# Both int8 turns by DMA, and the copy of the turned gated rows on GpSimd, in a conditioned FFN kernel

### What does this kernel compute?

```python
def cond(v, q, W3, b3, W2, b2):
    q_emb = relu(q @ W3 + b3)
    v_sum = jnp.sum(v, axis=1, keepdims=True)
    x = (n * v + v_sum) * q_emb[:, None, :]
    return relu(x @ W2 + b2)

def quant(x):
    s = 127.0 / jnp.clip(jnp.max(jnp.abs(x), axis=-1, keepdims=True), 1e-05, None)
    return jnp.clip(jnp.round(x * s), -128.0, 127.0) / s

def ffn(x, w13, w2, norm_w):
    x1, x3 = split(quant(x) @ w13.T)
    gated = jnp.square(relu(x1)) * x3
    inner = rmsnorm(gated, norm_w, 1e-5)
    return quant(inner) @ w2.T

out = x + ffn(cond(x, cond_1024, ...), w13, w2, norm_w)
```

### Which lines change?

From step 6 on the hidden rows are turned by a DMA transpose that SyncE issues ahead of the one for the gated rows; ScalarE still makes their copy. In the same steps the copy of the turned gated rows goes from ScalarE to the end of GpSimd's step. The gated transpose waits in addition for the copy of two tiles earlier, and the hidden copy for the up products of the tile two before.

```diff
+        turned_hidden = sb("turned_hidden", [P, 2, P], I16)
...
+        HIDDEN_DMA_FROM = LOOP_FROM
...
+        def hidden_by_dma(t):
+            return not isinstance(t.i, int) or t.index >= HIDDEN_DMA_FROM
+
+        def wait_turned_hidden(engine, t):
+            if hidden_by_dma(t):
+                engine.wait_ge(turned_hidden_ready[t.j], (t.i * (UNROLL // 2) + (t.c // 2 + 1) - HIDDEN_DMA_FROM // 2) * 16)
+            else:
+                done(engine, turn_h_ready, t)
...
                     sp.dma_start(out_t[bass.ds(t.index, 1), :, :], y[:, slot(t), :]).then_inc(y_stored[t.j], 16)
+                t = s.ahead(ROUND_AHEAD)
+                if t.live and hidden_by_dma(t):
+                    done(sp, hq_ready, t)
+                    sp.sem_inc(turn_asked, 1)
+                    sp.dma_start_transpose(turned_hidden[:, t.j, :], hq[:, t.j, :].bitcast(I16)).then_inc(turned_hidden_ready[t.j], 16)
                 t = s.ahead(-1)
                 if t.live and by_dma(t):
+                    if not t.before(DMA_FROM + 2):
+                        done(sp, iqT_ready, t.ahead(-2))
+                        sp.sem_inc(turn_asked, 1)
                     done(sp, gq_ready, t)
...
             def leave_turn_by_pool(t):
                 wait_turned(pool, t)
                 done(pool, out_ready, t.ahead(-2))
-                done(pool, iqT_ready, t.ahead(-1))
+                pool.sem_inc(copy_asked, 1)
                 pool.tensor_copy(out=iqT[:, t.j, :, :].rearrange("p (k b) n -> p k b n", b=2),
                                  in_=turned[:, t.j, :, :].rearrange("p k n -> p (k n)").bitcast(I8).rearrange("p (k n b) -> p k b n", k=TURNS, b=2)).then_inc(iqT_ready, 1)
...
                     pool.tensor_tensor(inv2[:, t.q:t.q + 1], steps[:, t.j, 0:1], powers[:, t.j, 1:2], ALU.mult).then_inc(inv2_ready, 1)
                 if s.before(DOWN_BEHIND):
                     scale_x(s.ahead(SCALE_AHEAD))
+                if not s.before(LOOP_FROM) and s.ahead(2).live:
+                    leave_turn_by_pool(s.ahead(-TURN_BEHIND))
...
                 if s.ahead(TURN_AHEAD).live and not filling:
-                    turn_hidden(s.ahead(TURN_AHEAD))
+                    if not hidden_by_dma(s.ahead(TURN_AHEAD)):
+                        turn_hidden(s.ahead(TURN_AHEAD))
...
             def leave_turn_hidden(t):
-                done(act, turn_h_ready, t)
-                act.activation(xqT[:, t.j, :, :], turn_h.bitcast(I8).rearrange("p (n k) -> p k n", k=KD), ACT.Copy).then_inc(xqT_ready, 1)
+                wait_turned_hidden(act, t)
+                done(act, x3_ready, t.ahead(-2))
+                pairs = turned_hidden[:, t.j, :] if hidden_by_dma(t) else turn_h
+                act.activation(xqT[:, t.j, :, :], pairs.bitcast(I8).rearrange("p (n k) -> p k n", k=KD), ACT.Copy).then_inc(xqT_ready, 1)
...
                 if full:
-                    leave_turn(s.ahead(-TURN_BEHIND))
                     if s.ahead(ROUND_AHEAD).live:
                         hidden_normed(s.ahead(ROUND_AHEAD))
```

More of the change, by code:

```diff
@@ L218, in adaln_ffn_kernel @@
         turned_ready = [sem(f"turned_ready{j}") for j in range(2)]
+        turned_hidden_ready = [sem(f"turned_hidden_ready{j}") for j in range(2)]
+        copy_asked = sem("copy_asked")
         turn_asked = sem("turn_asked")
@@ L395, in _, with leave_turn_by_pool @@
                                pattern=[[-1, P]], channel_multiplier=1).then_inc(ident_ready, 1)
+            def leave_turn_by_pool(t):
+                wait_turned(pool, t)
+                done(pool, out_ready, t.ahead(-2))
+                pool.sem_inc(copy_asked, 1)
+                pool.tensor_copy(out=iqT[:, t.j, :, :].rearrange("p (k b) n -> p k b n", b=2),
+                                 in_=turned[:, t.j, :, :].rearrange("p k n -> p (k n)").bitcast(I8).rearrange("p (k n b) -> p k b n", k=TURNS, b=2)).then_inc(iqT_ready, 1)
             def scale_x(t):
@@ L418, in scale_x @@
                                    ALU.add).then_inc(zT_ready, 1)
-            def leave_turn_by_pool(t):
-                wait_turned(pool, t)
-                done(pool, out_ready, t.ahead(-2))
-                done(pool, iqT_ready, t.ahead(-1))
-                pool.tensor_copy(out=iqT[:, t.j, :, :].rearrange("p (k b) n -> p k b n", b=2),
-                                 in_=turned[:, t.j, :, :].rearrange("p k n -> p (k n)").bitcast(I8).rearrange("p (k n b) -> p k b n", k=TURNS, b=2)).then_inc(iqT_ready, 1)
             pool.wait_ge(qemb_ready, 1)
@@ L466, in step @@
                     scale_x(s.ahead(SCALE_AHEAD))
+                if not s.before(LOOP_FROM) and s.ahead(2).live:
+                    leave_turn_by_pool(s.ahead(-TURN_BEHIND))
+                if s.first_is(LOOP_FROM - 1):
+                    done(pool, iqT_ready, s.ahead(-TURN_BEHIND))
             run(pool, step)
@@ L628, in hidden_normed @@
                 scale_known(act, t)
-                done(act, turn_h_ready, t.ahead(-2))
+                if not t.before(2):
+                    wait_turned_hidden(act, t.ahead(-2))
                 act.activation(hq[:, t.j, :], hb[:, t.j, :], ACT.Relu, scale=scale_of(t)).then_inc(hq_ready, 1)
             def leave_turn_hidden(t):
-                done(act, turn_h_ready, t)
-                act.activation(xqT[:, t.j, :, :], turn_h.bitcast(I8).rearrange("p (n k) -> p k n", k=KD), ACT.Copy).then_inc(xqT_ready, 1)
+                wait_turned_hidden(act, t)
+                done(act, x3_ready, t.ahead(-2))
+                pairs = turned_hidden[:, t.j, :] if hidden_by_dma(t) else turn_h
+                act.activation(xqT[:, t.j, :, :], pairs.bitcast(I8).rearrange("p (n k) -> p k n", k=KD), ACT.Copy).then_inc(xqT_ready, 1)
             def leave_turn(t):
```

### Where does the old version spend its time?

One profiled execution on the slowest core, in us unless ns is written; L12 is line 12 of the kernel. 1 busy time (PEld: TensorE's weight loads), 2 busy tenths in 40 slices (PEclk: granted clock), 3 DMA queues, 4 the chain that ended last, 5 costly groups with the idle time before them and its releaser, 6 DMA issues.

```text
span 176.1 us, 4154 instructions
## 1 busy us (share of the span) xinstructions
PE 167.3 (95%) x1055; PEld 154.0 (87%) x1055; DVE 146.8 (83%) x343; ACT 138.0 (78%) x267; POOL 117.4 (67%) x235
## 2 busy tenths in 40 slices
PE   7999987999989999999999999999999999999573
PEld 2578876999989999999999999999999999999573
DVE  1787998989699999998889889888888987788952
ACT  2288978898689888888988888888889888897630
POOL 1579975988747887778767758586767683336630
PEclk9999999999999999999999999999999999999979
DMA  5992210223434434333334333433333332233521
GB/s 148 325 378 80 60 32 4 66 72 115 112 89 112 113 84 126 88 95 105 97 101 112 99 103 112 112 100 99 93 99 89 104 82 67 75 86 86 151 80 60
DMA packets 26637, 18.52 MB, mean 105 GB/s; under 512 B 13313, under 2 KB 25474, under 8 KB 26626
## 3 DMA queue, kind: packets, MB, share of 16 engines
q1 hardware_dynamic: 26626, 18.40, 36.4%
HBM read 11.44 MB, written 4.19 MB: 89 GB/s over the span
## 4 chain that ended last, share of the span: by engine, by line
PE 65%; ACT 3%; DVE 3%; DMA 2%; issue 2%; DVEq 0%; ACTq 0%; SPq 0%
PE ps_x L514 33%; PE ps_out L563 19%; PE ps_h L496 10%; DMA turned<-gq 2%; PE ps_x L563 2%; ACT iqT L641 1%; DVE y L831 1%; PE ps_turn_h L504 1%; DVE gq L819 1%; DVE gq L812 1%; ACT r L681 0%; DVE g L756 0%; ACT rr L684 0%; ACT gg L701 0%; ACT hq L630 0%
## 5 line engine op out<-in xcount | busy, mean ns | idle before, releaser
L514 PE MATMUL ps_x<-w_hi,xqT 128*128 128x352 f32 x256 | 82.7, 325 | 0.7 <-ACT xqT L634 0.7
L514 PE MATMUL ps_x<-w_lo,xqT 128*128 128x352 f32 x256 | 82.0, 322 | 0.0
L514 PEld LDWEIGHTS ps_x<-w_hi,xqT 128*128 128x128 f32 x256 | 48.1, 188 | 1.8 <-ACT xqT L634 1.6
L514 PEld LDWEIGHTS ps_x<-w_lo,xqT 128*128 128x128 f32 x256 | 48.1, 188 | 0.0
L563 PE MATMUL ps_out<-w_hi,iqT 128*128 128x256 f32 x174 | 45.1, 296 | 0.5 <-DVE y L831 0.5
L459 POOL TENSOR_TENSOR powers<-squares,exponents 128x3 f32<-128x3 f32 x32 | 28.3, 883 | 18.0 <-DVE squares L744 15.8
L563 PEld LDWEIGHTS ps_out<-w_hi,iqT 128*128 128x128 f32 x174 | 32.9, 189 | 3.7 <-issue 0.8
L563 PE MATMUL ps_out<-w_lo,iqT 128*128 128x256 f32 x145 | 35.8, 282 | 0.0
L731 DVE SCALAR_TENSOR_TENSOR g<-ps_x,squares,rr 128x704 f32<-128x704 f32 x31 | 29.4, 949 | 7.0 <-ACT rr L684 6.7
L496 PE MATMUL ps_h<-w2c_sb,zT 128*128 128x256 f32 x128 | 34.2, 391 | 0.9 <-DVE squares L783 0.9
L812 DVE SCALAR_TENSOR_TENSOR gq<-g,powers,normw_rows 128x512 int8<-128x512 f32 x64 | 32.9, 554 | 1.9 <-POOL powers L459 1.7
(11 more groups left out here) (80 smaller groups left out, 187.0 us busy)
## 6 DMA issues: line engine op xcount, KB each, us to landing
x_res<-x SPq DMA_DIRECT2D x32, 128.0 KB, 2.2
out<-y SPq DMA_DIRECT2D x32, 128.0 KB, 2.0
xT<-x_turned SPq DMA_DIRECT2D x31, 128.0 KB, 2.3
w_raw<-w SPq DMA_DIRECT2D x4, 352.0 KB, 6.3
w_raw<-w SPq DMA_DIRECT2D x2, 384.0 KB, 6.0
turned<-gq SPq DMA_TRANSPOSE x28, 2.3
normw_rows<-norm_w SPq DMA_DIRECT2D x1, 352.0 KB, 6.3
head_sb<-head SPq DMA_DIRECT2D x1, 321.0 KB, 3.2
```

The source lines that it names most:

```text
L514: last = pe.matmul(ps[:, bank, 0:HB], xqT[:, t.j, k, :], w[:, part, bank, k, :], start=(n == 0), stop=(n == len(parts) - 1))
```

### How long did it take before?

| | before |
|---|---|
| measured time, median of 3 runs | 179.46 us |
| the profiled execution's own time | 177.87 us |
| its span in the trace | 176.1 us |
| TensorE products busy | 167.3 us (95%) |
| VectorE busy | 146.8 us (83%) |
| ScalarE busy | 138.0 us (78%) |
| GpSimd busy | 117.4 us (67%) |
| DMA queue, share of 16 engines | 36.4% |
| chain that ended last | TensorE 65% (ps_x 33%, ps_out 19%, ps_h 10%), ScalarE 3%, VectorE 3%, DMA 2% |

### What did the forecast say?

TensorE was taken to bound the steady loop at 4.84 us a tile; the late copy's chain of waits makes it 5.9, so 24 x 1.06 = 25 us are added: 204.5 us, 198 to 211 in 8 of 10 cases.

### What happened to the run time?

New time over old: 1.152, so slower.

The changed kernel takes 206.18 us (median of 4 runs, 205.25 to 206.28) against 179.19 us before (median of 4). The ratio is 1.152, with a 95% interval of 1.143 to 1.161: slower by 15%. Some executions of a kernel run in a slower state, at a lower granted clock; the ratios here are of the other runs, and where the runs of an experiment spread widely their range is given.

What follows compares the result with a forecast made beforehand.

Steps and rivals of the forecast that it cites:

- The copy comes too late: Steady loop, end of GpSimd's step: iqT is copied behind inv, over 2 us after the down products want it.
- The size: Steady loop: 5.9 us a tile against 4.84, so 24 x 1.06 = 25 us added, about 204.5 us.
- The ring: Steady loop: down products, VectorE's residual ahead of the peak, powers, inv, GpSimd's late copy, products again; 5.9 us a turn.
- The terms of the ring: Products 1.36 us, releasing y about 0.2, y's start to inv's end 3.23, copy 0.96, releasing TensorE about 0.15; 5.9 us.
- Transfers: Steady loop: turned hidden rows asked for most of a period early, gated landing hidden likewise; neither should set the period.
- The way to the other side: GpSimd's chain over 2 us earlier through ScalarE's freed time, TensorE gapless: about 177 us; no chance of its own given.

### Why was the prediction right, and where it wasn't?

The main cause of the slowdown is the place of the copy in GpSimd's order. The copy writes iqT, the turned gated rows that the down products read; it stands behind powers and inv of a step, and the down products want it before those are ready. The kernel went from 179.19 to 206.18 us, 27.0 us more, and TensorE waits 22.9 us for iqT. When the same engine makes the same copy one tile earlier, the time falls to 183.71 us, 6.5 us above the 177.21 us of the kernel before measured beside it. With the moved copy alone, the hidden rows turned on TensorE as before, it is 203.73 us.

- **The copy comes too late.** Forecast: iqT would be there over 2 us after TensorE wants it. Right: its first such wait in the changed kernel is 2.28 us, and it then settles at 0.8 to 0.9 us a tile, as everything slides to the longer period.
- **The size.** Forecast: 5.9 us a tile instead of 4.84, for 24 tiles, so 25 us and 204.5 us in all. Measured: 5.87 us a tile and 206.18 us. From the first GpSimd copy to the last are 23 periods in 137.1 us; at 4.84 us they would be 111.3, an excess of 25.8.
- **The ring.** Forecast: the lateness feeds back through the residual, because VectorE does it ahead of the row peak that powers waits for, and one turn of this ring takes 5.9 us. This step missed for the steady state. With the residual moved behind the peak the kernel still took 200.83 us, and fifteen steady periods took 87.92 us with it and without it. A second ring of two tiles, 11.71 us, holds that period: from the down products into the up products that follow on TensorE, through the gate and the rounding into GpSimd's scaling of x, and down GpSimd's step to the late copy. In every second tile the chain of waits goes down VectorE's step instead, with the residual and the peak in it, so the two sides are nearly even. In the last three periods, where GpSimd has no x left to scale, the chain is the ring of the forecast, and there it takes 5.46 us. No run cut the second ring.
- **The terms of the ring.** In one steady tile the operations of the forecast's ring took 5.78 us instead of 5.9: the products 1.58 us (forecast 1.36), the release of the residual 0.20 (about 0.2), from the residual's start to inv's end 3.16 (3.23), the copy from inv's end on 0.78 (0.96), the release of TensorE 0.06 (about 0.15). That the forecast hit the period is in part luck: errors of both signs offset one another, and the ring that it left out is as long as the one that it named.
- **The first and the last tiles.** The forecast had no term for TensorE's clock. In the changed kernel it fell twice to 0.52 to 0.63 of full speed behind waits of 2.28 us for the copy, and the three periods from 51.38 to 72.61 us took 7.1 us each: 3.6 us above three of 5.87. With the residual behind the peak TensorE's clock stayed at 1.00 and the first four periods took 23.6 us instead of 27.3; how much of that is the clock's no run shows by itself. The last four periods took 5.48 us each, 1.5 us below four of 5.87. The two cancel in part.
- **Transfers.** Forecast: they wouldn't end the ring. Right for the change as it is: from 40 to 150 us one wait was for a turned hidden tile (1.9 us), and ahead of its 25 copies GpSimd waited 0.3 us in all. But the hidden turn is not free: with it alone, the copy back on ScalarE, the kernel took 185.89 us beside 177.21, and its chain of waits shows SyncE asking for the gated rows behind the hidden ones, and ScalarE, which waited 20.2 us for them from 45 to 160 us, making the next hidden rows only behind their copy.
- **The way to the other side.** About 177 us was given for a copy in time. That was too low: with the copy made one tile earlier, and so in time, GpSimd is the bound, without a gap at 5.14 us a tile, and the kernel took 183.71 us; with the hidden turn back on TensorE as well it took 185.94 us at 5.15 us a tile. The 0.06 us that the turn takes of TensorE doesn't show there.

### What carries over to other kernels?

An engine with idle time in sum is not free at the moment that counts: before work is moved there, read when the operations it will stand behind end, and when its result is wanted. Here idle GpSimd time of about a third hid a place in its order that was 2 us too late, and one tile of distance took the cost from 27.0 us to 6.5 us. Then ask which bound comes next: behind the lateness stood GpSimd's full step at 5.14 us a tile, above the 4.84 that TensorE needed, and 0.65 us of it was one operation that VectorE's peak held up.

### What did the hardware show?

TensorE's granted clock followed its pauses. Windows of 2 us of the changed kernel (window: us, busy us and instructions of PE, PEld, DVE, ACT, POOL, then granted clock, DMA share, GB/s):

```profile
50.00:52.00 2.00, 0.11 (x1) 0.00 (x0) 2.00 (x4) 1.26 (x4) 1.76 (x4) 1.00 0.50 122
52.00:54.00 2.00, 1.61 (x8) 1.62 (x9) 1.14 (x4) 0.27 (x2) 1.83 (x5) 0.63 0.49 139
54.00:56.00 2.00, 2.00 (x10) 2.00 (x10) 0.79 (x2) 0.00 (x0) 0.09 (x1) 0.52 0.26 53
56.00:58.00 2.00, 2.00 (x14) 2.00 (x13) 0.56 (x2) 1.16 (x2) 1.06 (x3) 1.00 0.59 191
```

TensorE did nearly nothing from 50 to 52 us and, in the same view, from 64 to 66 us (0.01 us busy). In the two windows behind each pause the grant was 0.52 to 0.63 (0.54 and 0.60 behind the second), mostly its lower level of 1.2 GHz; then it was at 2.4 again. With the shorter waits of the steady loop, 0.8 to 0.9 us, it stayed at 1.00, and with the residual behind the peak, where TensorE's products waited 1.5 us at the longest, it was 1.00 from 45 to 160 us. The Trainium skill, "TensorE: Matmul & The Clock Gate", section "What's actually happening", says that the throttled state is the default and that activity releases it; the trace agrees, by the 0.52 behind a pause and the 1.00 in the steady loop.

GpSimd's one-column operation squares took 0.19 us with VectorE idle (with the residual behind the peak, at 107.86 us) and 0.84 us when VectorE's peak ran: with the copy one tile earlier it began at 95.88 and ended at 96.72, just after the peak at 96.67. And VectorE's rounding of 128 columns, 0.34 to 0.35 us in the kernel before, took 0.92 there beside GpSimd's copy, which had started 0.19 us earlier, and ended 0.15 us after it. The Trainium skill, "SBUF — State Buffer", section "Who interferes with whom", says that a VectorE instruction with two SBUF inputs contends with a GpSimd instruction that reads SBUF, and that the order of issue decides which of them blocks; both pairs here agree with it, as the one that started later ended 0.05 and 0.15 us after the other.
